# Layer 0 of a two-layer transformer: attention products on one engine with an operand in PSUM, normalisations on two others

### What is the reference?

```python
def _L0_attn_ref(x, W_Q, W_K, W_V):                 # Q, K, V: tokens x 16 heads x 8
    sK = softmax(swapaxes(K, -1, -2), axis=-1)      # over the heads
    tran_V = einsum('bldh,blhe->blde', sK, V)       # per token: 8 x 8
    out = einsum('blhd,blde->blhe', softmax(Q, axis=-1), tran_V)

h = layernorm(x) * (1 + ca) + sa
x = x + ga * _L0_attn_ref(h, ...)
h = layernorm(x) * (1 + cb) + sb
x = x + gb * ffn(h)                                 # silu(gate) * up, hidden width 384
# layer 1: its own normalisation, linear attention over all tokens, routed experts
```

### Which lines change?

P1 and P2 are made wholly by the vector engine, 1024 elements an instruction. The exponentials of K go to PSUM (`B[2]`, in an instruction of their own) and P1 reads them there; P2 reads the folded product straight from PSUM, so that its copy to `TV` by the scalar engine (ACT) goes. Z and Z3 are normalised on Pool, Z2 on ACT, as `x * RS + NM` with NM = -mean * RS made on Pool. Pool's steps for the second and third normalisation are one group (`rstd23`). The first Z is no longer made by DVE after its second group of statistics, but by Pool after its loop over the four groups. `back_down` on PE gets a wait.

```diff
@@ scalar engine
             def front_exp(p):
                 act.wait_ge(S("sub"), 2 * (p + 1))
-                nc.scalar.activation(E0[:, p % 2, :, :], S0[:, p % 2, :, :], ACT.Exp).then_inc(S("exp"), 1)
+                if p >= 1:
+                    act.wait_ge(S("p1"), 2 * p)
+                if p >= 4:
+                    act.wait_ge(S("x2"), p - 3)
+                nc.scalar.activation(B[2][:, 0:256].rearrange("p (t c) -> p t c", t=2), S0[:, p % 2, :, D:2 * D],
+                                     ACT.Exp).then_inc(S("exp"), 1)
+                nc.scalar.activation(E0[:, p % 2, :, 0:D], S0[:, p % 2, :, 0:D], ACT.Exp).then_inc(S("exp"), 1)
...
+            def back_z2(p):
+                act.wait_ge(S("nm23"), p + 1)
+                if p >= 1:
+                    act.wait_ge(S("z2T_ps"), p)
+                for j in range(2):
+                    nc.scalar.activation(Z2[:, j, :], X[:, 2 * p + j, :], ACT.Identity, bias=NMP[:, p, j:j + 1],
+                                         scale=RSP[:, p, j:j + 1]).then_inc(S("z2"), 1)
...
                     mid_tvT(a, 0)
                     mid_tvT(a, 1)
-                    mid_tv(a, 0)
-                    mid_tv(a, 1)
                 if m is not None:
+                    back_z2(m)
                     back_h2T(m)
@@ tensor engine
             def back_down(p):
                 pe.wait_ge(S("hid"), 2 * (p + 1))
+                if p + 3 < PAIRS:
+                    pe.wait_ge(S("sum"), 2 * (p + 4))
@@ vector engine
-                if g == 1:
-                    front_z(0)
...
             def mid_p1(p, j):
                 if p >= 1:
                     dve.wait_ge(S("tvT_ps"), 2 * (p - 1) + j + 1)
-                V.tensor_tensor(p1_out(j, 0, K1), p1_k(p % 2, j, 0, K1), p1_v(p % 2, j, 0, K1), ALU.mult)\
-                    .then_inc(S("p1d"), 1)
+                if p >= 3 and j == 0:
+                    dve.wait_ge(S("y_ps"), p - 2)
+                V.tensor_tensor(p1_out(j), p1_k(j), p1_v(p % 2, j), ALU.mult).then_inc(S("p1"), 1)
...
-                V.tensor_tensor(p2_out(j, 0, K2), p2_q(p % 2, j, 0, K2), p2_t(j, 0, K2), ALU.mult)\
-                    .then_inc(S("p2d"), 1)
+                V.tensor_tensor(p2_out(j), p2_q(p % 2, j), p2_t(j), ALU.mult).then_inc(S("p2"), 1)
...
-                if n is not None and n > 0:
-                    front_z(n)
-                if c is not None:
-                    back_z3(c)
-                if i == PAIRS - 1:
-                    back_hid(b)
-                if m is not None:
-                    back_z2(m)
-                if b is not None and i != PAIRS - 1:
+                if b is not None:
                     back_hid(b)
@@ Pool engine
             for g in range(4):
                 rstd(0, 4 * g, 4 * g + 4, "mv", "rs")
-            pool.wait_ge(s_wi, 16)
-            G.tensor_copy(WGU0[:, :], WGU0i[:, :]).then_inc(S("w0_cast"), 1)
...
+            def front_z(p):
+                if p >= 2:
+                    pool.wait_ge(S("zT_ps"), p - 1)
+                for j in range(2):
+                    t = 2 * p + j
+                    G.tensor_scalar(Z[:, p % 2, j, :], X[:, t, :], RS[:, 0, t:t + 1], NM0[:, t:t + 1], ALU.mult, ALU.add)\
+                        .then_inc(S("z"), 1)
+
+            def rstd23(i, m, c):
+                if m is not None:
+                    pool.wait_ge(S("mv2"), 2 * m + 2)
+                if c is not None:
+                    pool.wait_ge(S("mv3"), 2 * c + 2)
+                s = slice(0 if m is not None else 2, 4 if c is not None else 2)
+                G.tensor_scalar(VEP[:, i, s], MVP[:, i, s, 1], EPS, None, ALU.add).then_inc(S("var_eps"), 1)
+                added[0] += 1
+                G.tensor_scalar(NMP[:, i, s], MVP[:, i, s, 0], -1.0, None, ALU.mult).then_inc(S("neg23"), 1)
+                pool.wait_ge(S("var_eps"), added[0])
+                G.tensor_tensor(RSP[:, i, s], VEP[:, i, s], minus_half[:, 0:s.stop - s.start], ALU.pow)                    .then_inc(S("rs23"), 1)
+                pool.wait_ge(S("rs23"), i + 1)
+                pool.wait_ge(S("neg23"), i + 1)
+                G.tensor_tensor(NMP[:, i, s], NMP[:, i, s], RSP[:, i, s], ALU.mult).then_inc(S("nm23"), 1)
...
+            for g in range(4):
+                ts = slice(4 * g, 4 * g + 4)
+                G.tensor_scalar(NM0[:, ts], MV[:, 0, ts, 0], -1.0, None, ALU.mult).then_inc(S("neg0"), 1)
+                pool.wait_ge(S("neg0"), g + 1)
+                pool.wait_ge(S("rs"), g + 1)
+                G.tensor_tensor(NM0[:, ts], NM0[:, ts], RS[:, 0, ts], ALU.mult).then_inc(S("nm0"), 1)
+                if g == 0:
+                    pool.wait_ge(S("nm0"), 1)
+                    front_z(0)
+            pool.wait_ge(S("nm0"), 4)
+            pool.wait_ge(s_wi, 16)
+            G.tensor_copy(WGU0[:, :], WGU0i[:, :]).then_inc(S("w0_cast"), 1)
 
             for i in STEPS:
                 n, f, a, m, b, c = lead(i)
-                if m is not None:
-                    mid_p2(m, 0)
-                    mid_p2(m, 1)
                 if a is not None:
-                    mid_p1(a, 0)
-                    mid_p1(a, 1)
+                    front_norm(a)
+                if n is not None and n > 0:
+                    front_z(n)
                 if f is not None:
                     front_sub(f)
+                if m is not None or c is not None:
+                    rstd23(i, m, c)
                 if c is not None:
-                    rstd(2, 2 * c, 2 * c + 2, "mv3", "rs3")
-                if m is not None:
-                    rstd(1, 2 * m, 2 * m + 2, "mv2", "rs2")
-                if a is not None:
-                    front_norm(a)
+                    back_z3(c)
```

More of the change, by code:

```diff
@@ L122, in build @@
         RS = sb("RS", [128, 4, T])
+        NM0 = sb("NM0", [128, T])
+        MVP = sb("MVP", [128, PAIRS + 2, 4, 2])
+        VEP = sb("VEP", [128, PAIRS + 2, 4])
+        RSP = sb("RSP", [128, PAIRS + 2, 4])
+        NMP = sb("NMP", [128, PAIRS + 2, 4])
         Z = sb("Z", [128, 2, 2, D])
@@ L136, in build @@
         TVT = sb("TVT", [128, 2, 128])
-        TV = sb("TV", [128, 2, 64])
         AT = sb("AT", [128, 2, 128])
@@ L301, in heads, with p1_out, ek, p1_k @@
             return ap.rearrange("p t (h d) -> p t h d", d=HD0)
[L303 to L325, removed]
+        def p1_out(j):
+            return P1[:, j, :].rearrange("p (h d e) -> p h d e", d=HD0, e=HD0)
+        def ek(j):
+            return B[2][:, 128 * j:128 * j + 128]
+        def p1_k(j):
+            return ek(j).rearrange("p (h d) -> p h d", d=HD0).unsqueeze(3).broadcast_to([128, H0, HD0, HD0])
+        def p1_v(q, j):
+            v = QKV[:, q, j, 2 * D:3 * D].rearrange("p (h e) -> p h e", e=HD0)
+            return v.unsqueeze(2).broadcast_to([128, H0, HD0, HD0])
+        def p2_out(j):
+            return P2[:, j, :].rearrange("p (d h e) -> p d h e", h=H0, e=HD0)
+        def p2_q(q, j):
+            v = QN[:, q, j, :].rearrange("p (h d) -> p d h", d=HD0)
+            return v.unsqueeze(3).broadcast_to([128, HD0, H0, HD0])
+        def p2_t(j):
+            v = B[3 + j][:, 128:192].rearrange("p (d e) -> p d e", e=HD0)
+            return v.unsqueeze(2).broadcast_to([128, HD0, H0, HD0])
         @blk.scalar
@@ L351, in front_qkv @@
                 if p >= 2:
-                    act.wait_ge(S("p1d"), 2 * (p - 1))
-                    act.wait_ge(S("p1p"), 2 * (p - 1))
+                    act.wait_ge(S("p1"), 2 * (p - 1))
                 for j in range(2):
@@ L363, in mid_tvT @@
                 nc.scalar.activation(TVT[:, j, :], B[3 + j][:, 0:128], ACT.Copy).then_inc(S("tvT"), 1)
[L365 to L371, removed]
             def mid_aT(p, j):
@@ L553, in mid_sum_heads @@
             def mid_sum_heads(p, j):
-                pe.wait_ge(S("p1d"), 2 * p + j + 1)
-                pe.wait_ge(S("p1p"), 2 * p + j + 1)
+                pe.wait_ge(S("p1"), 2 * p + j + 1)
                 if p >= 1:
@@ L568, in mid_sum_d @@
             def mid_sum_d(p, j):
-                pe.wait_ge(S("p2d"), 2 * p + j + 1)
-                pe.wait_ge(S("p2p"), 2 * p + j + 1)
+                pe.wait_ge(S("p2"), 2 * p + j + 1)
                 for n in range(8):
@@ L960, in bn @@
                 dve.wait_ge(S("st"), stated[0])
[L962 to L967, removed]
             for g in range(4):
@@ L999, in front_sum @@
                 q = p % 2
-                dve.wait_ge(S("exp"), p + 1)
+                dve.wait_ge(S("exp"), 2 * p + 1)
+                V.tensor_reduce(SM[:, q, 32:48].rearrange("p (t d) -> p t d", t=2),
+                                B[2][:, 0:256].rearrange("p (t h d) -> p t d h", t=2, d=HD0),
+                                axis=AX.X, op=ALU.add).then_inc(S("sum"), 1)
+                dve.wait_ge(S("exp"), 2 * p + 2)
                 V.tensor_reduce(SM[:, q, 0:32].rearrange("p (t h) -> p t h", t=2), heads(E0[:, q, :, 0:D]),
-                                axis=AX.X, op=ALU.add).then_inc(S("sum"), 1)
```

(37 more changed lines are left out.)

### Where does the old version spend its time?

How to read it: one execution, slowest core, us unless ns; L and a number is a source line. 1 busy time by engine, 2 the same in 40 slices (tenths; PEclk the granted TensorE clock), 3 DMA queues, 4 the chain that set the end, 5 groups by cost and what they waited for, 6 DMA issues and landing times.

```text
span 311.7 us, 4783 instructions
## 1 busy us (share of the span) xinstructions
PE 246.1 (79%) x1396; PEld 179.4 (58%) x1396; DVE 200.0 (64%) x613; ACT 111.2 (36%) x245; POOL 178.7 (57%) x224
## 2 busy tenths in 40 slices
PE   8548799898897889789997885899989979777500
PEld 3416588776676767569886533567555655444300
DVE  2636676699999998753566559667657646364505
ACT  1042471646755723212106165243433314332000
POOL 1514962669669677322217035677777777777730
PEclk9875695999999999999999679899999999999955
DMA  7996000000000000000000024122222111222177
GB/s 234 369 387 251 2 0 0 4 0 0 0 3 0 2 0 0 2 1 2 0 2 0 0 61 80 35 60 49 55 51 54 51 53 52 53 52 51 51 203 209
DMA packets 17287, 19.32 MB, mean 62 GB/s; under 512 B 2704, under 2 KB 14608, under 8 KB 17008
## 3 DMA queue, kind: packets, MB, share of 16 engines
q1 hardware_dynamic: 14048, 12.90, 13.0%
q0 software_dynamic: 2496, 5.16, 6.6%
q10 hardware_dynamic: 720, 0.98, 0.9%
HBM read 14.36 MB, written 4.67 MB: 61 GB/s over the span
## 4 chain that ended last, share of the span: by engine, by line
PE 38%; DVE 24%; POOL 14%; DMA 10%; issue 8%; ACT 2%; SPq 2%; DVEq 0%; POOLq 0%; ACTq 0%
PE bank L893 6%; PE bank L911 4%; DMA WM<-z_rows,GI 4%; POOL RS L1401 4%; DVE P L1023 4%; DVE P L1014 3%; PE bank L827 3%; PE bank L549 3%; PE bank L572 3%; PE bank L810 2%; DMA X<-x_in_dram 2%; DMA y_rows<-W,DI 2%; DMA W1s<-y_rows 2%; POOL WM L1517 2%; DVE P L1293 2%
## 5 line engine op out<-in xcount | busy, mean ns | idle before, releaser
L1517 POOL DMA_INDIRECT WM<-z_rows,GI x39 | 37.9, 971 | 15.9 <-issue 7.6
L1525 POOL DMA_INDIRECT y_rows<-W,DI x39 | 38.4, 986 | 12.3 <-issue 9.1
L893 PE MATMUL bank<-WGU,W 128*128 x78 | 40.0, 595 | 0.0
L1347 DVE TENSOR_SCALAR W<-bank,WROW 128x128 f32<-128x128 f32 x39 | 13.7, 351 | 31.0 <-PE bank L911 22.3
L501 ACT ACTIVATE W<-bank 128x256 f32<-128x256 f32 x39 | 15.0, 384 | 42.9 <-PE bank L893 42.9
L950 DVE TENSOR_SCALAR Z<-X,MV,RS 128x128 f32<-128x128 f32 x54 | 23.3, 478 | 7.7 <-POOL RS L1401 7.2
L911 PE MATMUL bank<-WD1g,A 128*128 x156 | 26.3, 291 | 2.4 <-DVE A L1340 2.3
L911 PEld LDWEIGHTS bank<-WD1g,A 128*128 128x128 f32 x156 | 20.4, 190 | 10.7 <-issue 9.7
L600 PE MATMUL bank<-H2T,WGU 128*128 128x256 f32 x96 | 23.6, 380 | 0.0
L1398 POOL TENSOR_SCALAR VE<-MV 128x2 f32<-128x2 f32 (+1 forms) x24 | 5.6, 234 | 31.0 <-DVE MV L1037 21.6
L885 PEld LDWEIGHTS bank<-CF,WM 128*128 128x128 f32 x39 | 5.4, 140 | 30.9 <-DMA WM<-z_rows,GI 25.5
(11 more groups left out here) (215 smaller groups left out, 579.5 us busy)
## 6 DMA issues: line engine op xcount, KB each, us to landing
WGU<-wgu_dram SPq DMA_DIRECT2D x1, 2048.0 KB, 10.4
W1s<-y_rows SPq DMA_DIRECT2D x6, 256.0 KB, 5.3
z_rows<-Z SPq DMA_DIRECT2D x4, 260.0 KB, 5.0
X<-x_in_dram SPq DMA_DIRECT2D x4, 256.0 KB, 7.1
WD<-wd_dram SPq DMA_DIRECT2D x1, 1024.0 KB, 12.2
out_dram<-X SPq DMA_DIRECT2D x4, 256.0 KB, 2.5
WM<-wmod_dram ACTq DMA_DIRECT2D x2, 384.0 KB, 5.2
WM<-z_rows,GI POOLq DMA_INDIRECT x39, 2.6
```

What stands on the lines that cost most here:

```text
L893: mm(B[2 + j % 2][:, :], XT[j % 3], w[:, bass.ds(e * (2 * FE), 2 * FE)], start=True, stop=True)\
L1517: G.indirect_dma_start(GX[j % GATHERS], None, z_dram.ap(), bass.IndirectOffsetOnAxis(GI[:, j:j + 1].bitcast(U32), 0))\
L1525: G.indirect_dma_start(y_dram.ap(), bass.IndirectOffsetOnAxis(DI[:, j:j + 1].bitcast(U32), 0), YX[j % SCATTERS], None).then_inc(S(f"scatte ...
```

### How fast was the old version?

| | before |
|---|---|
| time, median of 3 | 315.04 us (313.98 to 316.67) |
| span of the profiled execution | 311.7 us |
| PE (matmul) busy | 246.1 us, 79% |
| DVE busy | 200.0 us, 64% |
| ACT busy | 111.2 us, 36% |
| POOL busy | 178.7 us, 57% |
| DVE busy from 64 to 112 us of the span | 46.4 of 48 us |
| POOL busy from 64 to 112 us | 37.0 of 48 us |

### What happened to the run time?

Slower: a run takes 1.3% more time than it did.

The changed kernel took 319.47 us (median of 4 runs, 317.50 to 322.28) against 315.00 us; the ratio is 1.0132, with a 95% interval of 1.0084 to 1.018. The ratio leaves out the run of 322.28 us, which counts as a slow run, over 1.5% above the fastest. The kernel is slower and inside the predicted range. The ratio lies outside the within-1% case that was thought likeliest, though its interval just reaches into that case.

What follows compares the result with a forecast made beforehand. DVE looked like the bound, but a loop through DVE, Pool and ACT was taken to close the step. The terms +5.3 - 1.0 - 1.1 - 1.6 - 1.2 = +0.4, plus 0.6, gave 316.0 us, between 311.0 and 320.0.

Steps and rivals of the forecast that it cites:

- within-1% case: Whole kernel: time within 1% of the kernel before, chance 0.55; faster by over 1% had 0.20, slower 0.25.
- The step that named this: Start: first Z after all four powers on Pool, modulation matmuls some 5 us later, projection and everything behind too; +5.3 us.
- Filling: Filling pipeline: P2 not waiting behind Pool's weight preparations, -1.1 us; first hidden layer not waiting for normalisations, -1.6 us.
- Steady steps: Steady steps: 12.23 us becomes about 12.05 with six normalisations off DVE; five steps give back 1 us.
- The piece of the sum that was mis-sized: Steady step, maxima to hidden layer: 0.58 us of the wait belongs to normalisations; the split exponential adds about 0.1.
- The 0.3 us that it put on the larger products: Steady step, DVE: P1 and P2 grow to 1024 elements, 1.2 us against 1.11 each, about 0.3 us more a step.
- Emptying: Emptying pipeline: the hidden layer waits for normalisations as in filling, and loses that wait; about -1.2 us.
- the 0.6: Added to the sum for the extra operations of the new chain on Pool; 0.6 us.
- The rival named in advance: PE: down projection waits for sums, list slips 1 us a step; with late start 320.5 us; slower by over 1%: 0.25.

### Why was the prediction right in its range and low in the time?

It forecast 316.0 us, no clear change, in a range of 311.0 to 320.0; the kernel took 319.47 us instead of 315.0. It had the delay at the start and the gain in the filling pipeline about right, and also that six normalisations less in a step are worth little. It had the emptying of the pipeline wrong. The runs spread from 317.50 to 322.28, so it is partly luck that their median stayed 0.5 us inside the range.

**The main cause of the loss is the late start.** The first Z moved from the vector engine, directly after its second group of statistics, to Pool behind all four powers. PE's transposes of Z stand ahead of the 24 modulation matmuls in its list, so these, and with them the first projection, came late. The kernel before with only its first Z made that late took 321.09 us beside 315.21: 5.9 us for this one move. The changed kernel with the first Z directly behind the first of the four powers took 311.81 us, 7.7 us below its own 319.47; that is earlier than the kernel before had it.

**The step that named this was right, and about right in size.** It said +5.3 us. In the two profiles the operand of the first projection came at 23.20 instead of 15.74, 7.5 us later. But in the profile of the kernel before the second group of input happened to arrive early, at 9.13 us; in the six others it came at 10.18 to 10.94. Counted from that arrival, the operand came after 12.93 us in the changed kernel. It came after 7.74 us in a run of the kernel before with its start unchanged (only the silus stood ahead of the exponentials) and the input at 10.71. That makes 5.2 us for the late Z, from one profile of the unchanged start. In that run the modulation matmuls took 5.12 us at a granted clock of 0.50, as they did after the change. The 3.50 us at 0.76 in the profile of before went with its early input, so the slower clock is not a cost that the change alone brings.

**Filling: right in the profile.** The prediction said -1.1 us for P2 no longer waiting behind Pool's weight preparations and -1.6 us for the first hidden layer no longer waiting for normalisations. From the first projection operand to the first hidden layer the trace shows 42.07 us instead of 45.08: -3.0 us against -2.7. PE's wait of 1.64 us for Pool's part of the first P2 is gone, and the silu ended 1.4 us sooner after the operand (41.97 us instead of 43.36). The hidden layer started 0.10 us after its silu instead of 1.72. This stretch varies, however: it took 43.24 us in a second profile of the same code for it, in the run that put only the last normalisations back.

**Steady steps: right that six normalisations less bring nearly nothing, though they brought not even the 1.0 us forecast.** A step ended by two paths at once: DVE's own list, 11.92 of 12.23 us busy, and the loop maxima, subtraction on Pool, exponentials, table load, silu, hidden layer, sums, products, maxima. The change took 2.3 us of work from DVE and left the loop as long as it was: three of the four steps took 12.20 or 12.21 us, before 12.21 to 12.23. The fourth took 12.69 at a granted PE clock of 0.87, which makes the four 49.30 us instead of 48.89; such a step, of 12.97 us at 0.87, stands in the profile of the kernel before with the silus first too. Two runs show the two paths. With the silus ahead of the exponentials the changed kernel took 312.58 us and a step 10.93 us instead of 12.20; the same edit in the kernel before gave 314.14 us beside 314.80, no change. The piece of the sum that was mis-sized is from the end of the maxima to the hidden layer. It was taken as 4.24 us plus 0.1 for the split exponential and is 4.72 us (84.96 to 89.68): the exponential got a wait for the residual addition, and with it its table load, which used to run while Pool subtracted, started at 85.39 and ended 0.3 us after the subtraction at 86.36. The estimate of 1.2 us for a product of 1024 elements held (2.35 us for two). The 0.3 us that it put on the larger products is less than that estimate gives: two pairs at 2.40 us against 2.22 and 2.13 before are 0.45; measured were 0.28 (2.35 and 2.28).

**Emptying: this step failed.** It said -1.2 us, since the hidden layer would no longer wait for normalisations there either. The next hidden layer after the last steady one did come earlier (9.46 us after it instead of 12.11), but nothing waited for it. PE's list has the transposes of Z2 ahead of the down projection, and Z2 now stood behind four operations in a row on Pool. From the last steady hidden layer to the last sum over tokens it took 36.81 us instead of 34.54, +2.3 us. With these last normalisations back on the vector engine, the piece from the last steady hidden layer to the last transposes of Z2 fell from 24.21 to 23.09 us, and the piece from the last hidden layer to the last sum from 6.59 to 6.15 us, to what they were before (23.16 and 6.12). This is one profile, and its total, 319.51 us, shows no gain. The remaining 0.7 us of the +2.3 stands beside a slower PE clock: in the changed kernel the down projection after those transposes took 2.72 us at 0.53, before 1.51 us at 1.00. It took 1.51 us in all three profiles of the kernel before and its variants, and 2.10 to 2.72 in three of the four of the changed kernel and its variants; with the silus first it took 1.51 there too. Whether the change brings that clock with it was not settled.

The sum of the trace is +7.5 - 3.0 + 0.4 + 2.3 = +7.1 us at the end of layer 0 (from unrounded terms), where the forecast had +5.3 - 2.7 - 1.0 - 1.2 + 0.6 = +1.0; the 0.6 was added for Pool's longer chain. The profiles differ from the forecast by the emptying (3.5 us), the start (2.2 us, nearly all of it the early input in the profile of before) and the steady steps (1.4 us, 0.5 of it the one step with the slower clock). In the median times 4.5 us are left of the 7.1.

The rival named in advance, PE's list slipping by 1 us a step through the down projection's wait for the sums, is not what made the kernel slower, though the time that went with it, 320.5 us, came near. That wait stayed in place when the steps fell to 10.93 us.

The Trainium skill, page "VectorE: DVE Perf Modes", section "The TRN2 errata", gives (N + 151)/0.96 ns for adding two float32 tensors of N elements per partition; for a product of 1024 that makes an estimate of 1.22 us. The trace agrees, with 1.19 us for P2 and 1.21 us for P1 as the means of the changed kernel.

### What carries over to other kernels?

When an engine is busy for the whole of a step, ask how much sooner the next path would let the step end, before counting what is taken from it: here the hidden layer had its silu 0.58 us before the busy engine was ready, and taking 2.3 us of work away could not give more than that. When an operation moves to another engine, read what stands ahead of it in that engine's list, first of all in the start and the end of the pipeline, which no steady step shows. An edit that is worth nothing in one kernel (the order of silu and exponential) can be worth 7 us after another bottleneck is gone, so it is worth trying again. Before a difference between two profiles is put down to a change, compare what the change cannot touch: here an input group that arrived early in one profile made the delay look 2 us larger.

### What was not expected of the hardware?

**The same 24 matmuls at three speeds.** The view by windows of the modulation matmuls, in the changed kernel, in the kernel before, with the first Z early, and in the kernel before with the silus first (where the input came later):

```profile
17.57:22.69 5.12, 5.12 (x25) 5.03 (x24) 0.00 (x0) 0.00 (x0) 2.62 (x8) 0.50 1.13 390
```

```profile
11.12:14.62 3.50, 3.50 (x25) 3.41 (x24) 2.08 (x15) 0.00 (x0) 3.01 (x5) 0.76 1.02 408
```

```profile
8.99:11.74 2.75, 2.75 (x25) 2.66 (x24) 0.87 (x4) 0.00 (x0) 0.00 (x0) 0.98 1.15 314
```

```profile
12.83:17.95 5.12, 5.11 (x25) 5.03 (x24) 1.95 (x15) 0.00 (x0) 3.88 (x6) 0.50 1.09 369
```

PE had run warm-up matmuls until about 8 us and then waited for the first Z for 8.98, 2.51, 0.84 and 4.83 us in these four. After the two longer waits all 24 ran at the lower of its two levels (0.50 of 2.4 GHz, 1.2 GHz), after the shortest nearly all at the upper. In these rows a late operand cost its delay and then the clock. The Trainium skill, page "TensorE: Matmul & The Clock Gate", section "What's actually happening", says that "the default state is throttled, and activity releases the throttle"; these four rows agree.

**The second SBUF operand.** In the kernel before, a DVE product of 704 elements with both operands in SBUF took 0.84 us where Pool's product had all but ended (a pair in 1.68 us, at 24.62, beside Pool until 24.75) and 1.11 us beside Pool's share (a pair in 2.22 us, at 101.80). In the changed kernel two products of 1024 elements, with one operand in PSUM, ran beside two products on Pool. The row of the kernel before, then those of the changed kernel:

```profile
24.62 1.68 DVE L1014 TENSOR_TENSOR P<-E,QKV 128x704 f32<-128x704 f32 x2
```

```profile
79.56 2.28 DVE L1024 TENSOR_TENSOR P<-QN,bank 128x1024 f32<-128x1024 f32 x2
79.73 0.63 POOL L1414 TENSOR_TENSOR QH<-E,RC 128x256 f32<-128x256 f32 x1 [0.92 <-DVE RC L1009]
...
80.44 0.73 POOL L1418 TENSOR_TENSOR QN<-QH,RC 128x256 f32<-128x256 f32 x1
```

The Trainium skill, page "SBUF — State Buffer", section "Who interferes with whom", says that a DVE instruction with two SBUF inputs contends with a Pool instruction that reads SBUF, and that one with at most one SBUF input, outside the 2-port modes, does not. The rows agree: the 1024 elements took 1.14 us each beside Pool's products, no more than the 1.17 us each (a pair in 2.35 us) of the other product, at 81.77, where Pool stood idle from 82.02 on.

**A table load without more behind it.** On ACT the load took 1.28 us and the activation behind it began 0.02 us after its end (87.42 to 88.70, then 88.72). The Trainium skill, page "ScalarE: Activation LUTs", section "What ACT_TABLE_LOAD costs", counts 2.66 us for a switch, 1.38 us of it a drain. No such gap is in these rows, and the measurement decides here.
